# The end of an eight-core kernel: the last tile in three pieces of columns, with GpSimd taking part of the last products and sums

## The diff under test

The second half of the last tile is computed in two pieces of 256 columns in separate PSUM banks, 32 matmuls each. The last tile is then gated, multiplied, added and stored in three pieces: columns 0 to 511, 512 to 767 and 768 to 1023. GpSimd does the product and the sum of tile 30 and of the first two pieces of tile 31; VectorE does those of the last piece. The sum of spikes of every piece stays on VectorE.

```diff
+LAST_COLUMNS = ((0, 512), (512, 768), (768, 1024))
...
+        def last_half(tt):                                     # TensorE
+            for piece, bank in enumerate((pY[3], pY[0])):
+                if piece == 1:
+                    E.wait_ge(v_ac, 2 * NT - 3)
+                for fc in range(32):
+                    w0 = C * (fc % 16) + 512 + 256 * piece
+                    mm = E.matmul(bank[:, 0:256], A["hsb"][:, 512 * fc + 128 * tt: 512 * fc + 128 * tt + 128],
+                                  A["prA" if fc < 16 else "prB"][:, w0: w0 + 256], start=(fc == 0), stop=(fc == 31))
+                mm.then_inc(p_y, 1)
...
-        gate(4 * NS - 1)                                       # ScalarE
+        for piece, (c0, c1) in enumerate(LAST_COLUMNS):
+            E.wait_ge(v_ac, 2 * NT - 1 + piece)
+            E.wait_ge(v_ot, NT - 2)
+            E.activation(A["gsb"][:, C + c0: C + c1], A["acc"][:, C + c0: C + c1], AF.Silu, scale=0.2).then_inc(a_g, 1)
...
-                if tt > 0:                                     # VectorE
+                if 0 < tt and 4 * s + tt - 1 < NT - 2:
                     finish(4 * s + tt - 1)
...
-        finish(4 * NS - 1)
+        E.wait_ge(p_y, 2 * NT)
+        spikes(2 * NT - 1, pY[3][:, 0:256], 0, 256)
+        E.wait_ge(p_y, 2 * NT + 1)
+        spikes(2 * NT - 1, pY[0][:, 0:256], 256, 256)
+        finish_last()                  # product and sum of columns 768 to 1023
...
+        tt = NT - 1                                            # SyncE
+        for piece, (c0, c1) in enumerate(LAST_COLUMNS):
+            if piece < 2:
+                E.wait_ge(g_ot, 2 + piece)
+            else:
+                E.wait_ge(v_ot, NT - 1)
+            E.dma_start(out_d[128 * tt: 128 * (tt + 1), c0: c1],
+                        A["xi"][:, C * (tt % 3) + c0: C * (tt % 3) + c1]).then_inc(d_o[tt % 3], 16)
...
+        for n, (tt, piece) in enumerate(((NT - 2, None), (NT - 1, 0), (NT - 1, 1))):   # GpSimd
+            c0, c1 = (0, C) if piece is None else LAST_COLUMNS[piece]
+            g = A["gsb"][:, C * (tt % 2) + c0: C * (tt % 2) + c1]
+            xi = A["xi"][:, C * (tt % 3) + c0: C * (tt % 3) + c1]
+            E.wait_ge(a_g, NT - 1 if piece is None else NT + piece)
+            E.wait_ge(d_s[tt % 2], 16 * (tt // 2 + 1))
+            E.tensor_tensor(g, A["sti"][:, C * (tt % 2) + c0: C * (tt % 2) + c1], g, ALU.mult).then_inc(g_me, 1)
+            E.wait_ge(g_me, n + 1)
+            E.wait_ge(d_i[tt % 3], 16 * (tt // 3 + 1))
+            E.tensor_tensor(xi, xi, g, ALU.add).then_inc(g_ot, 1)
```

More of the change, by code:

```diff
@@ L237, in build_program @@
     d_o = [sem("d_o%d" % n) for n in range(3)]
+    g_me, g_ot = sem("g_me"), sem("g_ot")
     p_d, p_s, p_t, p_o, p_y = (sem("p_" + n) for n in ("d", "s", "t", "o", "y"))
@@ L407, in tensor_engine @@
                         E.wait_ge(v_ac, m - 3)
+                    if m == 2 * NT - 1:
+                        last_half(tt)
+                        continue
                     for k, fc in enumerate(fc_order(s)):
@@ L683, in vector_engine, with spikes @@
                 add_bias(t, part)
-        def spikes(m):
+        def spikes(m, y=None, c0=0, cols=512):
             tt, nh = m // 2, m % 2
-            ah = A["acc"][:, C * (tt % 2) + 512 * nh: C * (tt % 2) + 512 * nh + 512]
-            E.wait_ge(p_y, m + 1)
+            y = pY[m % 4] if y is None else y
+            a0 = C * (tt % 2) + 512 * nh + c0
+            ah = A["acc"][:, a0: a0 + cols]
             if tt >= 2:
                 E.wait_ge(a_g, tt - 1)
-            own(E.tensor_single_scalar(ah, pY[m % 4], THS[0], ALU.is_gt))
+            own(E.tensor_single_scalar(ah, y, THS[0], ALU.is_gt))
             for k in range(1, 5):
                 E.wait_ge(v_me, me[0])
-                step = E.scalar_tensor_tensor(ah, pY[m % 4], THS[k], ah, ALU.is_gt, ALU.add)
+                step = E.scalar_tensor_tensor(ah, y, THS[k], ah, ALU.is_gt, ALU.add)
                 if k < 4:
@@ L704, in finish, with finish_last @@
             own(E.tensor_tensor(g, A["sti"][:, C * (tt % 2): C * (tt % 2) + C], g, ALU.mult))
+            E.wait_ge(v_me, me[0])
+            E.wait_ge(d_i[tt % 3], 16 * (tt // 3 + 1))
+            E.tensor_tensor(xi, xi, g, ALU.add).then_inc(v_ot, 1)
+        def finish_last():
+            tt, (c0, c1) = NT - 1, LAST_COLUMNS[2]
+            g = A["gsb"][:, C * (tt % 2) + c0: C * (tt % 2) + c1]
+            xi = A["xi"][:, C * (tt % 3) + c0: C * (tt % 3) + c1]
+            E.wait_ge(a_g, NT + 2)
+            E.wait_ge(d_s[tt % 2], 16 * (tt // 2 + 1))
+            own(E.tensor_tensor(g, A["sti"][:, C * (tt % 2) + c0: C * (tt % 2) + c1], g, ALU.mult))
             E.wait_ge(v_me, me[0])
@@ L718, in vector_engine @@
             for tt in range(4):
-                spikes(8 * s + 2 * tt)
-                if tt > 0:
+                m = 8 * s + 2 * tt
+                E.wait_ge(p_y, m + 1)
+                spikes(m)
+                if 0 < tt and 4 * s + tt - 1 < NT - 2:
                     finish(4 * s + tt - 1)
-                spikes(8 * s + 2 * tt + 1)
-        finish(4 * NS - 1)
+                if m + 1 < 2 * NT - 1:
+                    E.wait_ge(p_y, m + 2)
+                    spikes(m + 1)
+        E.wait_ge(p_y, 2 * NT)
[3 more added lines that the diff above has]
+        finish_last()
     def sync_engine(E):
@@ L795, in store_out @@
         def store_out(tt):
-            E.wait_ge(v_ot, tt + 1)
+            if tt < NT - 2:
+                E.wait_ge(v_ot, tt + 1)
+            else:
+                E.wait_ge(g_ot, 1)
             E.dma_start(out_d[128 * tt: 128 * (tt + 1), :], A["xi"][:, C * (tt % 3): C * (tt % 3) + C]).then_inc(
@@ L805, in sync_engine @@
         load_in(1)
-        for tt in range(NT):
+        for tt in range(NT - 1):
             store_out(tt)
@@ L815, in sync_engine @@
                 load_xn(tt // 4 + 2)
+        tt = NT - 1
+        for piece, (c0, c1) in enumerate(LAST_COLUMNS):
+            if piece < 2:
+                E.wait_ge(g_ot, 2 + piece)
+            else:
+                E.wait_ge(v_ot, NT - 1)
+            E.dma_start(out_d[128 * tt: 128 * (tt + 1), c0: c1],
+                        A["xi"][:, C * (tt % 3) + c0: C * (tt % 3) + c1]).then_inc(d_o[tt % 3], 16)
         for n in range(3):
-            E.wait_ge(d_o[n], 16 * len(range(n, NT, 3)))
+            E.wait_ge(d_o[n], 16 * (len(range(n, NT, 3)) + (2 if n == tt % 3 else 0)))
     def gpsimd_engine(E):
@@ L896, in gpsimd_engine @@
         load_pr(3)
+        for n, (tt, piece) in enumerate(((NT - 2, None), (NT - 1, 0), (NT - 1, 1))):
+            c0, c1 = (0, C) if piece is None else LAST_COLUMNS[piece]
+            g = A["gsb"][:, C * (tt % 2) + c0: C * (tt % 2) + c1]
+            xi = A["xi"][:, C * (tt % 3) + c0: C * (tt % 3) + c1]
+            E.wait_ge(a_g, NT - 1 if piece is None else NT + piece)
+            E.wait_ge(d_s[tt % 2], 16 * (tt // 2 + 1))
+            E.tensor_tensor(g, A["sti"][:, C * (tt % 2) + c0: C * (tt % 2) + c1], g, ALU.mult).then_inc(g_me, 1)
+            E.wait_ge(g_me, n + 1)
+            E.wait_ge(d_i[tt % 3], 16 * (tt // 3 + 1))
+            E.tensor_tensor(xi, xi, g, ALU.add).then_inc(g_ot, 1)
     block = stack.enter_context(nc.Block())
```

## The program it belongs to

```python
x = L0_attn_x                                   # (8, 4096, 1024) float32
xn = _layernorm(x, axis=-1)
s = _L0_attn_ref(xn, w_qkv, w_out, b_out)       # windowed attention, 8 heads
def _L0_ffn_ref(x, W_fc, W_proj):
    h = square(relu(x @ W_fc.T))                # 4096 hidden columns
    y = h @ W_proj.T                            # 1024 columns
    def step(mem, _):
        reset = spike_fn(mem - 1.0)
        mem_new = 0.9 * mem + y - reset
        return mem_new, spike_fn(mem_new - 1.0)
    _, spks = scan(step, zeros_like(y), length=5)
    return sum(spks) / 5
g = _silu(_L0_ffn_ref(xn, W_fc, W_proj))
return x + s * g
```

## Where the time went without the edit

| what | value |
|---|---|
| time, median of 3 runs | 1420.4 us (1420.31 to 1420.56) |
| the profiled execution | 1421.12 us; span 1419.6 us on core 0, 1415.8 to 1419.4 us on the others |
| granted TensorE clock, mean | 0.993 to 0.996 of full speed on the eight cores |
| TensorE matmuls | 97% of the span |
| VectorE / ScalarE / GpSimd busy | 47% / 26% / 3% |
| product `gsb<-sti,gsb`, 128x1024 bf16, VectorE (L704) | 684 ns |
| silu `gsb<-acc`, 128x1024 bf16, ScalarE (L522) | 1056 ns |

### Profiler output for the unedited kernel

One profiled execution on the slowest core, in us unless ns is written; L12 is line 12 of the kernel. 1 busy time (PEld: TensorE's weight loads), 2 busy tenths in 40 slices (PEclk: granted clock), 3 DMA queues, 4 the chain that ended last, 5 costly groups with the idle time before them and its releaser, 6 DMA issues.

```text
span 1419.6 us, 19556 instructions; the slowest of 8 cores (1415.8 to 1419.6 us)
## 1 busy us (share of the span) xinstructions
PE 1375.0 (97%) x6756; PEld 647.2 (46%) x6888; DVE 669.1 (47%) x1174; ACT 363.3 (26%) x633; POOL 43.1 (3%) x59
## 2 busy tenths in 40 slices
PE   7799999999999999999999999999999999999996
PEld 4344444444444454444444444444444444444443
DVE  2265565555553473363363264254265255246245
ACT  3243333333332243203103203202202302301300
POOL 1010010000010010000000000000000000000000
PEclk9899999999999999999999999999999999999999
DMA  9999989988666267041032032032023023012102
GB/s 172 191 190 173 152 145 155 131 171 142 147 120 140 53 208 237 1 127 52 1 104 74 1 105 75 1 104 75 1 79 100 1 67 106 7 37 76 36 21 84
DMA packets 100512, 137.06 MB, mean 97 GB/s; under 512 B 58176, under 2 KB 64448, under 8 KB 99392
## 3 DMA queue, kind: packets, MB, share of 16 engines
q1 hardware_dynamic: 79056, 89.65, 23.5%
q0 software_dynamic: 21360, 46.14, 19.1%
HBM read 113.89 MB, written 46.14 MB: 113 GB/s over the span
## 4 chain that ended last, share of the span: by engine, by line
PE 89%; DMA 6%; DVE 2%; issue 1%; POOL 0%; ACT 0%; DVEq 0%; SPq 0%; ACTq 0%; POOLq 0%
PE pD L305 31%; PE pS L417 15%; PE pO L417 15%; PE pD L285 11%; PE pD L296 7%; PE pD L314 7%; DMA wq<-w_qkv 3%; DMA pwT<-pw 2%; PE pO L360 1%; PE pS L335 1%; DMA xs<-x 0%; DVE pS L580 0%; DVE cc L582 0%; POOL wq L824 0%; PE pT L346 0%
## 5 line engine op out<-in xcount | busy, mean ns | idle before, releaser
L640 DVE TENSOR_TENSOR hsb<-hrl 128x512 bf16<-128x512 bf16 x256 | 108.1, 425 | 292.0 <-ACT hrl L440 291.9
L440 ACT ACTIVATE hrl<-pD 128x512 bf16<-128x512 f32 x256 | 153.0, 598 | 351.1 <-PE pD L305 344.3
L285 PE MATMUL pD<-xnT,wq 128*128 128x512 bf16 x993 | 224.2, 379 | 5.4 <-DMA wq<-w_qkv 3.2
L305 PE MATMUL pD<-xnc,fcA 128*128 128x512 bf16 x1006 | 222.7, 379 | 0.9
L305 PE MATMUL pD<-xnc,fcB 128*128 128x512 bf16 x1004 | 221.3, 379 | 1.1
L305 PEld LDWEIGHTS pD<-xnc,fcB 128*128 128x128 bf16 x1024 | 100.4, 98 | 120.7
L305 PEld LDWEIGHTS pD<-xnc,fcA 128*128 128x128 bf16 x1024 | 99.8, 98 | 119.8
L285 PEld LDWEIGHTS pD<-xnT,wq 128*128 128x128 bf16 x1024 | 97.6, 98 | 111.8 <-issue 4.4
L296 PE MATMUL pD<-wq,xnT 128*128 128x512 bf16 x512 | 121.2, 386 | 9.4 <-DMA wq<-w_qkv 6.1
L522 ACT ACTIVATE gsb<-acc 128x1024 bf16<-128x1024 bf16 x32 | 33.8, 1056 | 336.6 <-DVE acc L694 336.6
L314 PE MATMUL pD<-wo,oT 128*128 128x512 bf16 x506 | 114.6, 379 | 1.7 <-ACT oT L476 1.3
(11 more groups left out here) (64 smaller groups left out, 801.2 us busy)
## 6 DMA issues: line engine op xcount, KB each, us to landing
xi<-x SPq DMA_DIRECT2D x32, 512.0 KB, 5.2
out<-xi SPq DMA_DIRECT2D x32, 512.0 KB, 3.2
xt<-x SPq DMA_DIRECT2D x24, 512.0 KB, 7.2
xn_sc<-xnT POOLq DMA_DIRECT2D x8, 1024.0 KB, 8.0
st_sc<-stt SPq DMA_DIRECT2D x32, 256.0 KB, 3.8
wpr_sc<-w_projT POOLq DMA_DIRECT2D x16, 512.0 KB, 8.2
xnc<-xn_sc SPq DMA_DIRECT2D x8, 1024.0 KB, 9.0
sti<-st_sc SPq DMA_DIRECT2D x32, 256.0 KB, 5.4
```

What stands on the lines that cost most here:

```text
L285: mm = E.matmul(bank[:], A["wq"][:, base: base + 128], xnT[:, kc, c0: c0 + 512], start=(kc == 0), stop=(kc == 7))
L305: mm = E.matmul(bank[:], A["fcA" if part < 16 else "fcB"][:, w0: w0 + 128], A["xnc"][:, x0: x0 + 512], start=(kc == 0), stop=(kc == 7))
L440: E.activation(dst, pD[n % 3][:], AF.Relu if kind == "fc" else AF.Copy).then_inc(a_d, 1)
L640: E.tensor_tensor(A["hsb"][:, c0: c0 + 512], hr, hr, ALU.mult).then_inc(v_h, 1)
```

## Expected

TensorE was taken to bound the kernel until its last matmul, with an unhidden tail after it. A chain ending 3.2 us earlier and about 0.9 us off the last store made 4.1 us: 1416.3 us, range 1415.3 to 1417.8.

## Measured

About level: a run takes 0.3% less time than it did.

The kernel takes 1416.74 us instead of 1420.56 (medians of nine runs each), 3.8 us less: ratio 0.997, 95% interval 0.996 to 0.9981. The profiled execution took 1415.61 us, its span on core 0 is 1414.1 us, and the granted TensorE clock averages 0.994 to 0.997 on the eight cores (0.993 to 0.996 before).

The account below looks back on a forecast made before the run.

Parts of the forecast that it names:

- The chain on VectorE and ScalarE: Last quarter of the last tile, last matmul to last sum: 4.3 us, ending near 1413.3 instead of 1416.5, 3.2 us earlier.
- A comparison of 256 columns: VectorE on the last tile's narrow pieces: about 0.43 us each by the slope, 0.53 with the gap between them.
- The store: Last store at the kernel's end: a quarter of the size, of whose time about 0.9 us should go.
- Narrow matmuls with fresh weights: TensorE's last half: 256-column matmuls hide their weight loads, so nothing is lost and it still ends near 1409.0.
- under nearly four times VectorE's time: GpSimd's products and sums, 3.35 us at VectorE's rate: off the path if done by about 1413.

## Afterwards

### Why the prediction was right

**The main cause.** After its last matmul TensorE has nothing left to do, so what is then still to be done on the last columns costs its whole time. The change made that stretch 6.6 us instead of 10.6 (end of the last matmul to end of the span): 3.2 us less for a narrower last piece on VectorE and ScalarE, 0.8 less for a smaller last store. The time fell by 3.8 us, from 1420.56 to 1416.74. Forecast were 4.1 us and 1416.3 us. The gain is whole only because GpSimd had taken other work off VectorE: with the same pieces and all products and sums on VectorE the stretch was 8.9 us.

**The chain on VectorE and ScalarE.** For the last 256 columns it was forecast to take 4.3 us from the last matmul to the last sum, priced from the times of wider operations; it takes 4.34, against 7.52 before. A comparison of 256 columns takes 425 ns, as forecast (692 for 512), silu 0.42 (forecast 0.38), the product 0.29 (0.3), the sum 0.42 (0.43). It is the width of the last piece that counts: with the second half left whole, and GpSimd still at work on the rest, the chain took 6.29 us and the stretch to the end 8.7.

**The store.** A quarter of the size was to save 0.9 us. From the last sum to the end of the span it went from 3.1 to 2.3 us, 0.8 saved; with the pieces computed as in the change but one store of 512 KB at the end, it was 3.1 us again. Most of this came with the first halving: with the second half left whole, the last store was of 256 KB and the same time 2.4 us.

**TensorE.** Narrow matmuls with fresh weights were forecast to lose nothing. The last half took 7.15 us in 64 matmuls of 256 columns against 7.07 in 32 of 512.

**GpSimd.** The profile before had no price for its arithmetic, and the forecast only asked that it stay under nearly four times VectorE's time, put at 3.35 us in proportion to the columns. VectorE took 3.7 us when it did these six operations itself, and GpSimd takes 7.9, so the condition held. GpSimd takes 2.11 us for the 1024-column bf16 product (VectorE 0.68) and 2.13 for the float32 sum (VectorE 1.22): 3.1 and 1.7 times. Its last sum ends 2.3 us before VectorE's, so it stays off the path. The Trainium skill (GPSIMD Engine Reference, 3.1 Elementwise) has a float32 add about twice as slow as on VectorE. The sum here roughly agrees, at 1.7 times. That section has no figure for bf16; the product here is at 3.1.

**What the forecast did not separate.** It counted every link at its new width and treated GpSimd as something that must not be in the way; that VectorE would be free for the new pieces was taken for granted, though before it spent 1406.05 to 1408.13 on the product and sum of tile 30, the tile before the last. With the same three pieces but all products and sums on VectorE, the stretch after the last matmul was 8.9 us: VectorE never paused, began the comparisons of the last 256 columns 1.43 us after the last matmul instead of 0.18, and reached their product only behind those of the other pieces. With GpSimd given tile 30's product and sum alone and the last tile left whole, the kernel took 1422.55 us beside 1422.36 of the kernel before on that chip, the stretch 10.6 us. So neither half carries the gain: pieces alone, in that order of VectorE's work, bring 1.7 us of 4.0, moving tile 30 alone nothing, and both together 4.0, because small pieces help in full only when the engine of the chain is free as the last one arrives. Whether another order of VectorE's work would do as well without GpSimd was not tried.

**A reading that misleads.** In the profile after, VectorE's first comparison of the last 256 columns is put down to ScalarE, whose silu of columns 512 to 767 ended at 1407.54, and the chain that ended last goes through it:

```profile
1407.12 0.42 ACT gsb L554
1407.54 0.02 issue
1407.57 0.02 DVEq L712
1407.59 0.05 issue
1407.64 0.44 DVE acc L713
```

By the kernel's text that comparison does wait for a silu, but for that of tile 29, done long before; what holds it is the last matmul, which ends at 1407.46 (an end that the profile models), 0.18 us before it starts, the same 0.18 as in the kernel before (1408.99 to 1409.17). Before crediting a releaser it is worth asking which count the wait asks for.

### What to carry to other kernels

Where one engine bounds the kernel to its last instruction, what the other engines still do behind that is not hidden, and it is priced by the width of the last piece: split what the bounding engine produces last, so that all but the last piece is finished under it, down to the store. Then check that the engine of the chain is free when the last piece arrives; if it isn't, hand its other work to an idle engine, which may be several times slower as long as it ends before the chain does.

### What the runs showed of the hardware that was not expected

GpSimd took the same time for the bf16 product as for the float32 sum: 2.11 and 2.13 us for 1024 columns, 0.67 us for 256 of either, so about 1.9 ns a column and 0.2 us fixed, while VectorE does the bf16 product in 0.68 us and the float32 sum in 1.22. No run changed the type without the operation, so the two are not separated. VectorE's comparisons were not slowed by it: four of 512 columns took 3.08 us (1401.44 to 1404.52) with GpSimd adding until 1403.48, and 3.08 in the kernel before, and one of 256 columns with two inputs took 425 ns on average both beside GpSimd and in the run in which GpSimd did no arithmetic. The Trainium skill (SBUF — State Buffer, Who interferes with whom) says that GpSimd shares a port pair with VectorE, for which VectorE's operations with two inputs in SBUF contend. These comparisons have one there and one in PSUM, so the trace agrees; no run here put an operation of VectorE with both inputs in SBUF beside GpSimd's arithmetic.
